# Two gated layers on one core: quarters of the second layer normalised between convolved heads

### Which function is being tuned?

```
x = x + tanh(g_xattn[0]) * conv_heads0(layernorm(x), ctx)     # layer 0: long convolution, 16 heads of 8 channels
x = x + tanh(g_ffn[0])   * moe0(layernorm(x))                 # 8 experts, top 1, sigmoid score, shared expert
x = x + tanh(g_xattn[1]) * conv_heads1(ctx, ctx, layernorm(x))# layer 1: k = v = ctx, q = layernorm(x)
x = x + tanh(g_ffn[1])   * moe1(layernorm(x))                 # 64 experts, top 8, softmax, shared expert
# conv_heads1, for each head h and pair (i, j) of its 8 channels:
#   kv = k_i * v_j ; y = causal_conv(kv, ssm_kernel[h]) + D[h] * kv ; out_j = sum_i y_ij * q_i
# moe0: token t goes to expert argmax; xs = x * score ; out = down(silu(gate(xs)) * up(xs))
# moe1: W[t, e] = softmax of the 8 best logits ; out = sum_e W[t, e] * down_e(silu(gate_e) * up_e)
```

### What was edited?

In layer 0 the scaling of tokens moves from VectorE to ScalarE, behind a new semaphore of the score, and the stores of block results move from GpSimd's queue to SyncE's, between its loads. In layer 1 three quarters instead of two are normalised and turned during the convolution, one at a time between heads; the back transposes of the first half stand six heads before the end of the convolution instead of two; the third normalisation (n = 3) of each quarter stands before one of the last two heads. The token weights are turned behind the first pair of up products instead of the second, only the last quarter is turned behind the second, and the fourth up product stands before the first down products. A stretch of ten warming matmuls is left out.

```diff
# SyncE
+                for j in range(4):
+                    step(j, j % 2)
+                store_y(0, 0)
+                with sp.Fori(2, BLOCKS // 2 - 1) as i:
                     for par in range(2):
                         step(2 * i + par, par)
+                        store_y(2 * i + par - 3, 1 - par)
                 step(BLOCKS - 3, 0)
+                for j in range(BLOCKS - 6, BLOCKS):
+                    store_y(j, j % 2)
# GpSimd
-            for b in range(4):
+            for b in range(5):
                 gather(b)
-            rstd_of(2, range(2))
-            for b in range(4, B):
-                product1(KVS + b - 4)
+            rstd_of(2, (0,))
+            gather(5)
+            rstd_of(2, (1,))
+            for b in range(6, B):
+                product1(KVS + b - 6)
                 gather(b)
-            for g in range(KVS + 4, 2 * H):
+            for g in range(KVS + 2, H):
                 product1(g)
-            rstd_of(3, range(2))
+            rstd_of(2, (2,))
+            for g in range(H, 2 * H - 3):
+                product1(g)
+            for q in range(2):
+                rstd_of(3, (q,))
+                product1(2 * H - 3 + q)
+            product1(2 * H - 1)
...
-            rstd_of(2, range(2, 4))
             low(0, 1, 1)
+            rstd_of(2, (3,))
# ScalarE
+            act.wait_ge(s_score, 1)
+            act.wait_ge(s_xn[1], B)
+            for b in range(B):
+                act.activation(XS[:, b, :], XN[:, b, :], ACT.Copy, scale=score[:, b:b + 1]).then_inc(s_xs, 1)
...
-            for g in range(KVS):
+            for g in range(5):
                 conv_out(g)
-            normed_half(2, 0)
-            turned_half(2, 0, 0)
-            for g in range(KVS, H + 8):
+            normed_quarter(2, forward, 0)
+            conv_out(5)
+            turned_one(2, 0, 0)
+            for g in range(6, 8):
+                conv_out(g)
+            normed_quarter(2, forward, 1)
+            conv_out(8)
+            turned_one(2, 1, 1)
+            for g in range(9, 18):
+                conv_out(g)
+            normed_quarter(2, forward, 2)
+            for g in range(18, 20):
+                conv_out(g)
+            turned_one(2, 2, 0)
+            for g in range(20, H + 8):
                 conv_out(g)
...
-            normed_half(3, 0)
-            turned_half(3, 0, 6)
+            for q in range(2):
+                normed_quarter(3, forward, q)
+                turned_one(3, q, 6 + q)
+                conv_out(2 * H - 2 + q)
             logits_half(0)
             exps(0)
-            normed_half(2, 2)
+            normed_quarter(2, forward, 3)
             token_weights_out(0)
-            turned_half(2, 2, 6)
             shared_silu(0)
             silu(0, 0)
             high(0, 2, 0, 32)
             silu(1, 1)
+            turned_one(2, 3, 6)
             high(0, 3, 1, 32)
# VectorE
-            dve.wait_ge(s_xn[1], B)
-            for b in range(B):
-                dve.tensor_scalar(XS[:, b, :], XN[:, b, :], score[:, b:b + 1], None, ALU.mult).then_inc(s_xs, 1)
...
-            norm_stats(2, gathered, (0, 1))
+            norm_stats(2, gathered, (0, 1, 2))
...
-            norm_stats(2, gathered, (2, 3))
+            norm_stats(2, gathered, (3,))
# TensorE
-            for g in range(KVS):
+            for g in range(6):
                 convolve1(g)
-            turn_normed_half(2, 0, 0)
-            for g in range(KVS, 2 * H - 2):
+            turn_one(2, 0, 0)
+            for g in range(6, 9):
+                convolve1(g)
+            turn_one(2, 1, 1)
+            for g in range(9, 20):
+                convolve1(g)
+            pe.wait_ge(s_tv[2], 1)
+            turn_one(2, 2, 0)
+            for g in range(20, 2 * H - 6):
                 convolve1(g)
             back1(0)
-            for g in range(2 * H - 2, 2 * H):
+            for g in range(2 * H - 6, 2 * H - 2):
                 convolve1(g)
-            keep_warm(1, WARM_LN)
-            turn_normed_half(3, 0, 6)
+            for q in range(2):
+                turn_one(3, q, 6 + q)
+                convolve1(2 * H - 2 + q)
             keep_warm(1, WARM_ROUTE)
...
             up(0, 0, 0)
+            turn_weights(0)
             up(1, 1, 0)
-            turn_weights(0)
 
             pe.wait_ge(s_lgr, 1)
-            pe.wait_ge(s_wts, 1)
-            turn_normed_half(2, 2, 6)
-            up(2, 0, 0)
+            turn_one(2, 3, 6)
+            for g in range(2, 4):
+                up(g, g % 2, 0)
             shared1_down(0)
-            down(0, 0, 0)
-            step(1, 1, 0, 0)
+            for g in range(2):
+                down(g, g, 0)
```

More of the change, by code:

```diff
@@ L253, in gated_layers @@
         s_slot = sem("slots")
+        s_score = sem("score_made")
         s_xs = sem("scaled_tokens")
@@ L395, in _, with store_y @@
                 load_x(1, 1)
-                with sp.Fori(0, BLOCKS // 2 - 1) as i:
+                ys_r = ysort.rearrange("(j p) l -> p j l", p=P)
+                def store_y(j, par):
+                    sp.wait_ge(s_by, j + 1)
+                    sp.dma_start(ys_r[:, bass.ds(j, 1), :], YB[:, par:par + 1, :]).then_inc(s_byo[par], 16)
+                for j in range(4):
+                    step(j, j % 2)
+                store_y(0, 0)
+                with sp.Fori(2, BLOCKS // 2 - 1) as i:
                     for par in range(2):
                         step(2 * i + par, par)
+                        store_y(2 * i + par - 3, 1 - par)
                 step(BLOCKS - 3, 0)
+                for j in range(BLOCKS - 6, BLOCKS):
+                    store_y(j, j % 2)
             def toeplitz_again(g):
@@ L555, in _ @@
                 product1(g)
[L556 to L566, removed]
             pool.wait_ge(s_byo[0], 16 * ((BLOCKS + 1) // 2))
@@ L798, in normed_half, with turned_one @@
                     normed_quarter(n, forward, q)
+            def turned_one(n, q, bnk):
+                out_of_psum(n, VT, q, 0, bnk, s_tv[n])
             def turned_half(n, q0, bnk):
                 for q in range(q0, q0 + 2):
-                    out_of_psum(n, VT, q, 0, bnk + q % 2, s_tv[n])
+                    turned_one(n, q, bnk + q % 2)
             def logits_half(q0):
@@ L868, in _ @@
             act.activation(WSH[:, :], WS[:, :], ACT.Copy).then_inc(s_wsh, 1)
-            for g in range(H + 8, 2 * H):
+            for g in range(H + 8, 2 * H - 2):
                 conv_out(g)
@@ L1053, in _ @@
             settle()
-            own(dve.reciprocal(score[:, :], ex[:, :]))
-            settle()
+            dve.reciprocal(score[:, :], ex[:, :]).then_inc(s_score, 1)
             dve.wait_ge(s_pos, 1)
@@ L1615, in back1, with turn_one @@
                     turn_half(q, 6 + q % 2).then_inc(s_back[1], 1)
+            def turn_one(n, q, bnk):
+                pe.wait_ge(s_xn[n], 2 * q + 2)
+                turn_quarter(n, half_of(XN), q, bnk)
             def turn_normed_half(n, q0, bnk):
                 for q in range(q0, q0 + 2):
-                    pe.wait_ge(s_xn[n], 2 * q + 2)
-                    turn_quarter(n, half_of(XN), q, bnk + q % 2)
+                    turn_one(n, q, bnk + q % 2)
             def route_half(q0):
```

### Where does the old version spend its time?

One profiled execution on the slowest core, in us unless ns is written; L12 is line 12 of the kernel. 1 busy time (PEld: TensorE's weight loads), 2 busy tenths in 40 slices (PEclk: granted clock), 3 DMA queues, 4 the chain that ended last, 5 costly groups with the idle time before them and its releaser, 6 DMA issues.

```text
span 507.1 us, 7857 instructions
## 1 busy us (share of the span) xinstructions
PE 470.3 (93%) x1997; PEld 342.6 (68%) x2000; DVE 332.8 (66%) x508; ACT 225.2 (44%) x487; POOL 276.2 (54%) x315
## 2 busy tenths in 40 slices
PE   6999999979998779748999999999999999999995
PEld 3634464535557668536888888886788888888883
DVE  3678983422223395817898997666777777777773
ACT  2700015123333737653555554646555555555551
POOL 3497421761115798833555666744665555556650
PEclk9999999989999999988999999999999999999999
DMA  7299210212213554024555654444565555555441
GB/s 231 71 360 381 61 42 2 83 52 84 83 62 102 119 161 88 21 79 112 171 158 164 160 162 149 140 125 117 153 187 169 155 184 159 165 159 163 160 125 44
DMA packets 50818, 67.99 MB, mean 134 GB/s; under 512 B 7018, under 2 KB 30602, under 8 KB 50796
## 3 DMA queue, kind: packets, MB, share of 16 engines
q1 hardware_dynamic: 41104, 53.63, 36.2%
q10 hardware_dynamic: 8204, 10.03, 5.8%
q0 software_dynamic: 1488, 4.07, 2.4%
HBM read 61.38 MB, written 6.32 MB: 134 GB/s over the span
## 4 chain that ended last, share of the span: by engine, by line
PE 72%; issue 7%; POOL 7%; DVE 5%; DMA 4%; ACT 3%; SPq 0%; DVEq 0%; POOLq 0%; ACTq 0%
PE PS L1641 15%; PE PS L1643 15%; PE PS L1642 15%; PE PS L1528 6%; PE PS L1546 3%; POOL KV L509 2%; PE PS L1416 2%; PE PS L1604 2%; PE PS L1418 2%; PE PS L1417 2%; DMA X<-x 2%; POOL WL L595 2%; DMA TW<-kp1d 1%; PE PS L1606 1%; PE PS L1605 1%
## 5 line engine op out<-in xcount | busy, mean ns | idle before, releaser
L595 POOL TENSOR_TENSOR WL<-WR,WH 128x256 fp32r<-128x256 f32 (+1 forms) x128 | 153.4, 1220 | 123.0 <-ACT WH L794 122.9
L1641 PE MATMUL PS<-XH,WH 128*128 128x512 f32 x256 | 101.6, 397 | 8.3 <-POOL WL L595 8.2
L1642 PE MATMUL PS<-XL,WH 128*128 128x512 f32 x256 | 100.4, 392 | 0.0
L1643 PE MATMUL PS<-XH,WL 128*128 128x512 f32 x256 | 100.2, 391 | 0.0
L1225 DVE TENSOR_TENSOR TK<-SI,WB 128x512 f32<-128x512 f32 x64 | 83.7, 1308 | 8.1 <-DMA WB<-wtok 1.7
L849 ACT ACTIVATE HI<-TK 128x512 fp32r<-128x512 f32 x64 | 40.4, 632 | 88.7 <-DVE TK L1225 88.7
L794 ACT ACTIVATE WH<-WR 128x256 fp32r<-128x256 f32 (+1 forms) x128 | 65.1, 521 | 14.4 <-PE PS L1643 14.3
L1229 DVE TENSOR_TENSOR LO<-TK,HI 128x512 fp32r<-128x512 f32 x64 | 45.1, 705 | 33.7 <-ACT HI L849 33.5
L1641 PEld LDWEIGHTS PS<-XH,WH 128*128 128x128 f32 x256 | 48.5, 189 | 20.3 <-POOL WL L595 9.9
L1643 PEld LDWEIGHTS PS<-XH,WL 128*128 128x128 f32 x256 | 48.5, 189 | 10.3
L1642 PEld LDWEIGHTS PS<-XL,WH 128*128 128x128 f32 x256 | 48.5, 190 | 9.7
(11 more groups left out here) (171 smaller groups left out, 702.6 us busy)
## 6 DMA issues: line engine op xcount, KB each, us to landing
WR<-w SPq DMA_DIRECT2D x64, 256.0 KB, 2.7
WB<-wtok SPq DMA_DIRECT2D x128, 128.0 KB, 2.9
WR<-w SPq DMA_DIRECT2D x64, 128.0 KB, 2.4
GU<-gu ACTq DMA_DIRECT2D x8, 512.0 KB, 7.9
TW<-kp1d SPq DMA_DIRECT2D x32, 128.0 KB, 2.9
TW<-kp SPq DMA_DIRECT2D x16, 128.0 KB, 6.1
DN<-dn ACTq DMA_DIRECT2D x8, 256.0 KB, 8.3
xsort<-zero ACTq DMA_DIRECT2D x1, 1920.0 KB, 10.4
```

The costliest lines, as they stand in the source:

```text
L595: pool.tensor_tensor(WL[:, u, w], WR[:, u, w], WH[:, u, w].bitcast(F32), ALU.subtract).then_inc(s_wl[part], 1)
L1641: pe.matmul(dst, high, xh, start=start, stop=False)
L1642: pe.matmul(dst, high, xl, start=False, stop=False)
L1643: return pe.matmul(dst, low, xh, start=False, stop=stop)
```

### How long did it take before?

| | |
|---|---|
| median of 3 runs | 507.04 us (505.55 to 510.04) |
| profiled execution, its own time / its span | 508.75 us / 507.1 us |
| busy: TensorE, VectorE, ScalarE, GpSimd | 470.3, 332.8, 225.2, 276.2 us |
| 155 to 172 us (end of blocks, first heads): TensorE busy, GpSimd busy | 13.30 of 17.00, 10.10 |
| 172 to 180 us: TensorE, GpSimd | 5.44 of 8.00, 7.46 |
| 180 to 201 us (convolved heads): TensorE, VectorE, GpSimd | 18.77 of 21.00, 15.95, 20.60 |
| 201 to 237 us (entry to the pairs): TensorE, VectorE, granted clock | 24.29 of 36.00, 22.55, 0.91 |
| 237 to 330 us (pairs of the first half): TensorE, VectorE | 93.00 of 93.00, 80.56 |

### What was expected?

At the pairs' entry TensorE was taken to wait on ScalarE's chain; in the convolution GpSimd was taken as busy nearly throughout. The sum was 507.04 - 7 - 1.2 - 0.5 = 498.3 us; predicted 498.5 us, range 494 to 503.

### Did it help?

Run time went down by 1.0%.

The changed kernel took 502.26 us (median of 4, 501.96 to 503.62) beside 507.46 us for the kernel before (505.55 to 510.04): a ratio of 0.9899, 95% interval 0.9851 to 0.9948. So the change is faster, by 5.2 us in the one and 7.7 us in the other; 498.5 us was forecast.

What follows compares the result with a forecast made beforehand.

Steps and rivals of the forecast that it cites:

- two of its terms: Layer 0, forecast to gain 1.2 us from an earlier scatter, and the layer 1 convolution, forecast to gain 0.5 us.
- The entry: Start of the weight pairs in layer 1: earlier token weights and an earlier fourth up product gain 7 us.
- ScalarE's chain: At the pairs' entry: weight turns, quarter copies, table load, silus and high parts that hold TensorE, to come about 5 us earlier.
- The two terms: At the pairs' entry: first down product about 5 us earlier, plus 2 of 2.75 us from the fourth up product filling TensorE's wait.
- Layer 0: First layer: scaling the tokens leaves VectorE for ScalarE, which has time, so the first scatter starts earlier, gaining 1.2 us.
- The step as put: Layer 0: first scatter starts at 89.95 us though slots were cast by 88.70; moving the scaling to ScalarE gives 1.2 us.
- The convolution: Layer 1 convolution: heads start earlier on VectorE, against rstd steps among its products and two more ScalarE round trips; gain 0.5 us.
- The step that failed: Layer 1 convolution: GpSimd busy 20.60 of 21.00 us; three rstd steps of about 1.6 us and two round trips cost; 0.5 us gained.
- The other side that I named: Convolution ends 4 us later, idle TensorE loses clock, overfull VectorE paces the pairs: 509 us; no separate chance given.

### Why was the prediction right in its range and wrong in two of its terms?

The main cause of the gain is the order of work at the pairs' entry: put alone on the kernel before, it took 508.9 us to 501.04, a ratio of 0.9846. Layer 0's part alone (tokens scaled on ScalarE, block results stored from SyncE's queue) took it to 504.36. The end of the convolution, as the change has it, gives back 4.9 us: with the old end put back the changed kernel took 496.37 us, against 501.28 (on two chips, where the kernel before took 508.9 and 508.96). The parts add up: 508.9 - 7.9 - 4.5 = 496.5 us, beside the 496.37 measured, which has the early quarters in it as well.

- **The entry was forecast at 7 us, and the sum held.** Turning the token weights behind the first up product was to bring ScalarE's chain about 5 us earlier, and the fourth up product ahead of the first down product was to keep TensorE at work. ScalarE's last high part came 5.07 us earlier (222.56 after 227.63), TensorE's wait before the third up product fell from 5.74 to 3.13 us, and from the first matmul of the layer 1 routing to that of the fifth up product it was 26.59 us instead of 32.77. The two terms came out otherwise than counted: the first down product came 3.85 us earlier (232.41 after 236.26), not 5, with TensorE at a granted clock of 0.50 for 5.90 us behind the wait; and at the fifth up product the lead is 6.68 us, so the fourth brought 2.83 us where 2 was counted. It doesn't stand in the long wait itself, which is ahead of the third; what it takes away are TensorE's waits of 0.81 and 0.94 us ahead of the shared expert's and the first down product. I also gave part of the gain to the quarter that leaves this place, and with both quarters there the order alone gave 25.29 us, where the changed kernel has 26.59 and, in a second execution, 25.17.
- **Layer 0 was forecast at 1.2 us and is worth 4.5.** The step as put was right for the scatter: it began 0.31 us behind the slots, where it had been 1.25, and from the score to the first block it was 17.29 us instead of 18.43. The term left out two things. Behind the shorter gap before the first block (1.25 us, not 2.40) TensorE kept its full clock, 1.00 over the next 6 us and not 0.72, so the first eight expert matmuls took 3.7 us and not 5.4. And the stores, which I put at nothing: on SyncE's queue they no longer hold the last block's copy, which had waited 1.33 us for a store to land, the gathers start earlier, and from first head to routing it is 47.80 us with layer 0's part alone where it was 50.07. Scaling and stores were not timed apart, so it is by the traces alone that I put these 2.27 us down to the stores.
- **The convolution was forecast to gain 0.5 us, and in the traces it lost 2.70.** Set against layer 0's part alone it lost 4.97 (52.77 and 47.80). The step that failed is the reading of the stretch as GpSimd's, with rstd steps and round trips through ScalarE as the only price. I didn't ask when the back transposes, moved from two heads to six before the end, would find their input. VectorE makes their last input, the sixteenth sum (of the first half's last head), no earlier for that: at 193.47 us with the transposes early, and at 193.83 with the old end. They came to it 3.80 us early, and TensorE then ran at a granted clock of 0.51 for 5.00 us. With only the transposes early and the third normalisation behind all heads the kernel took 500.58 us, so 4.2 of the 4.9 us are theirs. The other 0.7 us, a difference near the runs' spread, fall to the normalisations that wait for a head's copy; up to the routing they cost 1.77 us in the traces. The early quarters themselves, which I had taken for the gain, bring 0.10 us from first head to routing.
- **Why the stretch wasn't GpSimd's alone.** In the kernel before, from 180.00 us to the last sum at 195.96, VectorE is busy for 15.95 of 15.96 us and GpSimd for all of them: the mean over 21 us hid that VectorE was full too. And GpSimd's busy time is more than its own need. The second product of a head takes it 0.84 us as long as VectorE multiplies, and 0.39 us once VectorE's last product has ended (194.77 us), so a head takes it 1.38 us in the first case and 0.93 in the second.

```profile
193.61 0.60 POOL L543 TENSOR_TENSOR KV<-CN 128x256 f32<-128x256 f32 x1
194.18 0.84 POOL L548 TENSOR_TENSOR KV<-CN 128x128 f32<-128x128 f32 x1
194.99 0.60 POOL L543 TENSOR_TENSOR KV<-CN 128x256 f32<-128x256 f32 x1
195.56 0.39 POOL L548 TENSOR_TENSOR KV<-CN 128x128 f32<-128x128 f32 x1
```

- **The other side that I named**, 509 us, had rstd steps and round trips end the convolution 4 us later, with lost clock, and VectorE too full to keep the new lead. The late end came in that size (4.9 us), but mostly from the transposes' wait; the slower time didn't come, because VectorE did keep the lead: TensorE was busy for 93.00 of 93 us behind the entry.

Two terms were off in opposite directions, about 3.3 us too little and 5.5 too much, so the sum came nearer to the measured time than its parts. That the time lies within the range is in part luck.

### What carries over to other kernels?

Before moving an instruction earlier in an engine's list, look up when its last input is made in the trace of before; if the producer doesn't move, the instruction only turns later work of its own engine into waiting work. An engine that is busy throughout may be held up inside its instructions: compare one instruction's time with and without the other engine at work. Where a wait is a chain through one engine's list, try first to reorder that list so that the longest chain starts first, and to put ready work ahead of what waits: here that brought 7.9 us, and a quarter less in the same place nothing beside it. A change in several parts should be timed part by part: here one part, the early end of the convolution, hid that the rest was worth 12.5 us (508.9 to 496.37).

### What did the runs show of the hardware?

- VectorE's first product of the changed kernel began at 168.75 us and took 3.65 us, where most later ones took 0.85 or 0.86. GpSimd's products, which began just before it, ran from 168.45 to 172.65 without a break and without a slowing until the last one.

```profile
168.75 3.65 DVE L1183 TENSOR_TENSOR Y<-Y,VT 128x512 f32<-128x512 f32 x1 [2.34 <-ACT VT L675]
```

```profile
168.45 0.63 POOL L557 TENSOR_TENSOR KV<-CN 128x256 f32<-128x256 f32 x1
169.02 0.41 POOL L562 TENSOR_TENSOR KV<-CN 128x128 f32<-128x128 f32 x1
...
171.24 0.60 POOL L557 TENSOR_TENSOR KV<-CN 128x256 f32<-128x256 f32 x1
171.81 0.84 POOL L562 TENSOR_TENSOR KV<-CN 128x128 f32<-128x128 f32 x1
```

The Trainium skill, "SBUF — State Buffer", section "Who interferes with whom", says that a VectorE instruction with two inputs in SBUF contends with a GpSimd instruction that reads SBUF, and that whichever issues second fully blocks. The trace agrees that one blocks, and shows VectorE held over a row of seven GpSimd instructions, not over one; the eighth was then the slow one, at 0.84 us. The delay goes on into the sixteenth sum: VectorE began its heads 5.51 us earlier than before (168.75 after 174.26), and its two last sums ended 2.49 us earlier (193.47 after 195.96). Whether the back transposes would find their input in time without it was not tried.

- What a gap costs in clock isn't told by its length alone. Two waits of 3.13 us before the third up product left TensorE at a granted clock of 0.50 over 5.90 us in the changed kernel, and of 0.68 over 5.40 us with the convolution's end put back; in a second execution of the changed kernel a wait of 3.11 us left it at 0.74 over 5.90 us; a wait of 2.12 us, with the entry's order alone on the kernel before, left it at 1.00 (2.4 GHz).

```profile
223.10:229.00 5.90, 5.90 (x14) 4.63 (x15) 5.17 (x7) 0.73 (x2) 1.46 (x1) 0.50 0.35 112
```

```profile
218.60:224.00 5.40, 5.39 (x17) 4.27 (x18) 4.67 (x7) 0.74 (x2) 1.47 (x1) 0.68 0.36 113
```

```profile
223.73:229.63 5.90, 5.90 (x20) 4.79 (x21) 5.17 (x7) 0.71 (x2) 1.47 (x1) 0.74 0.33 105
```

```profile
223.10:227.00 3.90, 3.89 (x17) 3.24 (x18) 3.80 (x5) 0.59 (x2) 1.30 (x1) 1.00 0.65 196
```

Each line is the stretch behind such a wait, in the order of the sentence: stretch, length, busy us and counts of TensorE, its weight loads, VectorE, ScalarE and GpSimd, granted clock, DMA share, GB/s.
